# A transformer stack of 48 layer-batches: stages in a new order, and the next layer's weights loaded in pieces

### What does this kernel compute?

```python
# DIM = 128, DEPTH = 6, HEADS = 16, DIM_HEAD = 64, WINDOW = 32, DIM_INNER = 341
def attn_layer(x, Wqkv, qs, ksc, Wo):
    q, k, v = jnp.split(x @ Wqkv, 3, -1)              # split into heads
    q = l2norm(q) * qs
    k = l2norm(k) * ksc
    q = q * cos * scale + rotate_half(q) * sin * scale
    k = k * cos * inv + rotate_half(k) * sin * inv
    out = local_attention(q, k, v)                    # own window and the one before it
    return out @ Wo

def ffn_layer(x, g, bln, W1, b1, W2, b2):
    mu = x.mean(-1, keepdims=True)
    var = ((x - mu) ** 2).mean(-1, keepdims=True)
    xn = (x - mu) / jnp.sqrt(var + 1e-05) * g + bln
    a, gate = jnp.split(xn @ W1 + b1, 2, -1)
    return a * jax.nn.gelu(gate, approximate=False) @ W2 + b2

for i in range(DEPTH):
    x = attn_layer(shift_tokens(x), Wqkv[i], q_scale[i], k_scale[i], Wo[i]) + x
    x = ffn_layer(shift_tokens(x), ln_g[i], ln_b[i], W1[i], b1[i], W2[i], b2[i]) + x
```

### What was edited?

All five engine lists are reordered and the slots are dealt out anew. "--" marks a stage of the unit two steps back, and the first and last steps are written out for that depth. w_qkv of the next layer comes in eight pieces, one per batch, between vb1 and vb2 on SyncE's list; w_o, w_1, w_2 and the small vectors get a semaphore each and are loaded after the last use of what they overwrite. Stages wait for just the weights that they use.

```diff
+PIECE = 3 * INNER // BATCH
...
+    def load_qkv(self, sp, io, l, half, piece):
+
+        columns = bass.ds(piece * PIECE, PIECE)
+        sp.dma_start(self.w_qkv[:, half, :, :].rearrange("p b n -> p (b n)")[:, columns],
+                     io["w_qkv"][l][:, columns]).then_inc(self.S["w_qkv"], 16)
...
 PE_ORDER = stages(
-    "q0 k0 qT3- kT3- r2- s3- vb2- k1 va2- kT0 q1 qT0 v0 r3- k2 va3- vb3- s0 q2 wo- qT1 r0 v1 kT1 centre- vb0 va0 "
-    "var- q3 v2 s1 k3 qT2 h0- kT2 h1- r1 h2- s2 vb1 v3 va1 y- ")
+    "qT2- v2- q3- r1- h0-- h1-- h2-- kT2- vb1- va1- v3- s2- k0 kT3- q0 qT3- y-- r2- s3- k1 vb2- va2- kT0 r3- q1 "
+    "vb3- qT0 k2 va3- v0 q2 s0 wo- r0 kT1 qT1 va0 vb0 centre- s1 var- k3 v1 ")
 DVE_ORDER = stages(
-    "rotate_q0 rotate_k0 norms0 s3- scale_k0 vb2- scale_q0 va2- rotate_k1 turn2- rotate_q1 va3- vb3- turn3- "
-    "norms1 s0 scale_q1 rotate_q2 residual- scale_k1 rotate_k2 norms2 vb0 va0 scale_k2 scale_q2 z- rotate_q3 s1 "
-    "rotate_k3 turn0 hid0- norms3 hid1- hid2- s2 scale_q3 vb1 va1 scale_k3 turn1 y- ")
+    "rotate_k1- turn2-- rotate_q1- vb3-- norms1- va3-- turn3-- scale_k1- scale_q1- s0- rotate_k2- rotate_q2- "
+    "residual-- va0- vb0- norms2- s1- scale_q2- z-- turn0- scale_k2- rotate_k3- rotate_q3- hid0-- hid1-- norms3- "
+    "hid2-- vb1- va1- turn1- scale_k3- s2- scale_q3- rotate_k0 rotate_q0 norms0 y-- s3- scale_k0 vb2- va2- "
+    "scale_q0 ")
 ACT_ORDER = stages(
-    "v3- square_q0 square_k0 qT3- kT3- r2- norm0 square_k1 kT0 exp3- qT0 square_q1 r3- v0 square_q2 norm1 "
-    "square_k2 exp0 shift- qT1 r0 kT1 square- norm2 v1 root- square_q3 v2 affine- square_k3 qT2 exp1 to_gelu- "
-    "gate0- kT2 gate1- r1 gate2- to_exp- norm3 next exp2 ")
+    "square_k0 kT3- square_q0 exp2- qT3- norm0 r2- exp3- square_k1 kT0 r3- square_q1 qT0 norm1 v0 square_q2 "
+    "square_k2 exp0 r0 shift- qT1 kT1 square- norm2 root- exp1 square_k3 v1 affine- qT2 to_gelu- square_q3 r1 "
+    "gate0- v2 gate1- gate2- kT2 to_exp- norm3 next v3 ")
 POOL_ORDER = stages(
-    "fold1- add_q1- add_k1- add_q2- fold2- add_k2- fold3- add_q3- add_k3- fold0 add_k0 add_q0 ")
+    "add_q0-- fold1-- add_k1-- add_q1-- add_q2-- fold2-- add_k2-- fold3-- add_k3-- add_q3-- fold0- add_k0- ")
 SP_ORDER = stages(
-    "vb0 vb1 vb2 vb3 ")
+    "vb0 vb1 weights vb2 vb3 ")
 
 
 SLOTS_OF = (
-    "q0 r2 vb2 q1 vb3 q2 r0 centre k3 r1 va1",
-    "kT3 s3 kT0 qT0 r3 va3 s0 qT1 kT1 va0 v2 qT2 kT2 s2 y",
-    "k0 va2 v0 wo v1 s1 h1 vb1",
-    "qT3 k1 k2 vb0 q3 h0 h2 v3",)
+    "qT2 r1 h1 va1 k0 r2 vb2 r3 qT0 va3 s0 r0 vb0 s1",
+    "h0 vb1 kT3 qT3 s3 va2 q1 v0 wo va0 k3",
+    "v2 kT2 v3 q0 kT0 vb3 q2 qT1 centre",
+    "q3 h2 s2 y k1 k2 kT1 v1",)
...
-                        batch = b if back == 0 or b is None else (BATCH - 1 if starts is not None else b - 1)
+                        batch = None if b is None else (b + BATCH - back) % BATCH
...
+            def next_weights(unit, batch, starts, layer):
+
+                ahead = (layer + 1) % DEPTH
+                if starts is not None:
+                    for kind in "qkv":
+                        wait(sp, kind + "_filled", unit, 0)
+                        passed(sp)
+                    sp.wait_ge(S["tables"], layer + 1)
+                    passed(sp)
+                    early.load_qks(sp, io, ahead, (layer + 1) % 2)
+                early.load_qkv(sp, io, ahead, (layer + 1) % 2, batch)
+
             def layer_end(it, l):
 
-                for kind in "qkv":
-                    wait(sp, kind + "_filled", it, 0)
-                    passed(sp)
-                sp.wait_ge(S["tables"], l + 1)
-                passed(sp)
-                early.load_qkv(sp, io, (l + 1) % DEPTH, (l + 1) % 2)
                 if not isinstance(l, int):
-
+                    wait(sp, "wo_filled", it - 1)
+                    early.load_o(sp, io, l)
+                    wait(sp, "h_filled", it - 1, NJ - 1)
+                    early.load_1(sp, io, l)
+                    wait(sp, "y_filled", it - 1)
+                    early.load_2(sp, io, l)
                     wait(sp, "y_read", it - 1)
-                    early.load_ff(sp, io, l)
+                    early.load_small(sp, io, l)
...
                     if n == 0:
-                        pe.wait_ge(S["w_" + kind], 16 * (layer + 1))
-                        passed(pe)
+                        wait_weights(pe, "qkv", unit)
...
                 elif kind == "wo":
-                    pe.wait_ge(S["w_ff"], 16 * W_FF * (unit // BATCH + 1))
-                    passed(pe)
+                    wait_weights(pe, "o", unit)
```

More of the change, by code:

```diff
@@ L66, in __init__ @@
         self.vb = sb("vb", [P, VTILES, 2, HEADS, VA])
[L67 to L83, removed]
+        self.S = {n: sem("ws_" + n) for n in ("const_loaded", "const_ready", "w_qkv", "qks_loaded", "w_o", "w_1", "w_2",
+                                              "w_small", "cleared", "mask_loaded", "kept", "fetched")}
@@ new lines, in load_o, with load_1, load_2, load_small @@
+    def load_o(self, sp, io, l):
+        sp.dma_start(self.w_o[:, :, :].rearrange("p c n -> p (c n)"), io["w_o"][l]).then_inc(self.S["w_o"], 16)
+    def load_1(self, sp, io, l):
+        sp.dma_start(self.w_1[:, :, :, :].rearrange("p a j n -> p (a j n)"), io["w_1"][l]).then_inc(self.S["w_1"], 16)
+    def load_2(self, sp, io, l):
+        sp.dma_start(self.w_2[:, :, :], io["w_2"][l].rearrange("(j p) n -> p j n", p=JW)).then_inc(self.S["w_2"], 16)
+    def load_small(self, sp, io, l):
+        sp.dma_start(self.b_1[:, :, :].rearrange("p a j -> p (a j)"), io["b_1"][l]).then_inc(self.S["w_small"], 16)
+        sp.dma_start(self.vec[:, :], io["vec"][l]).then_inc(self.S["w_small"], 16)
@@ L85, in kept, with load_qks @@
+    def load_qks(self, sp, io, l, half):
+        sp.dma_start(self.qks[:, half, :, :].rearrange("p a n -> p (a n)"), io["qk_scale"][l]).then_inc(self.S["qks_loaded"], 16)
+    def load_qkv(self, sp, io, l, half, piece):
+        columns = bass.ds(piece * PIECE, PIECE)
+        sp.dma_start(self.w_qkv[:, half, :, :].rearrange("p b n -> p (b n)")[:, columns],
+                     io["w_qkv"][l][:, columns]).then_inc(self.S["w_qkv"], 16)
     def kept(self):
@@ L121, in _ @@
             sp.dma_start(mask32[:, :, :], io["mask"]).then_inc(early.S["mask_loaded"], 16)
-            early.load_qkv(sp, io, 0, 0)
+            for piece in range(BATCH):
+                early.load_qkv(sp, io, 0, 0, piece)
+            early.load_qks(sp, io, 0, 0)
             sp.dma_start(early.rot[:, :, :, :], io["rot"]).then_inc(early.S["const_loaded"], 16)
-            early.load_ff(sp, io, 0)
+            early.load_o(sp, io, 0)
+            early.load_1(sp, io, 0)
+            early.load_2(sp, io, 0)
+            early.load_small(sp, io, 0)
         @block.gpsimd
@@ L623 @@
 SLOT = {(kind, n): k for k, names in enumerate(SLOTS_OF) for kind, n, _ in stages(names)}
-PROJECTIONS = [(kind, n) for kind, n, _ in PE_ORDER if kind in ("q", "k", "v")]
-ROTATIONS = [(kind, n) for kind, n, _ in DVE_ORDER if kind.startswith("rotate")]
+PROJECTIONS = [(kind, n) for kind, n, _ in sorted((x for x in PE_ORDER if x[0] in ("q", "k", "v")), key=lambda x: x[2])]
+FIRST_ROTATION = next((kind, n) for kind, n, _ in DVE_ORDER if kind.startswith("rotate") and n == 0)
 VTILES = 3
@@ L689, in windowed_stack @@
         VB_DMAS = [3] + [4] * (TPB - 1)
-        W_FF = 5
+        WEIGHT_DMAS = {"qkv": BATCH, "o": 1, "1": 1, "2": 1, "small": 2}
         CONSTS = 7
@@ L706, in wait_vb, with wait_weights @@
             eng.wait_ge(vb_ready[t], 16 * VB_DMAS[t] * (unit + 2))
[L708 to L712, removed]
+        def wait_weights(eng, name, unit):
+            eng.wait_ge(S["w_" + name], 16 * WEIGHT_DMAS[name] * (unit // BATCH + 1))
+            passed(eng)
         def slot(kind, n=0):
@@ L720, in units @@
         def units(eng, order, stage, layer_end=None):
+            deepest = max(back for _, _, back in order)
             def step(it, l, b, first, looped):
@@ L735, in step @@
                     layer_end(it, l)
-            step(0, 0, 0, 0, False)
             if order is PE_ORDER:
-                for first in range(1, RUN):
-                    step(first, 0, None, first, True)
+                for first in range(RUN):
+                    step(first, 0, None, first, False)
                 eng.addr_align(FETCH)
@@ L745, in units @@
             else:
-                with eng.Fori(1, BATCH) as b:
-                    step(b, 0, b, 1, True)
+                for first in range(max(deepest, 1)):
+                    step(first, 0, first, first, False)
+                with eng.Fori(max(deepest, 1), BATCH) as b:
+                    step(b, 0, b, deepest, True)
                 with eng.Fori(1, DEPTH) as l:
@@ L751, in units @@
                         step(l * BATCH + b, l, b, BATCH + 1, True)
-            step(DEPTH * BATCH, None, BATCH, DEPTH * BATCH, False)
+            for late in range(deepest):
+                step(DEPTH * BATCH + late, None, late, DEPTH * BATCH + late, False)
```

(38 more changed lines are left out.)

### What does the profiler show before the change?

The page is one execution under the profiler, slowest core; times in us unless marked ns, Lnnn a source line. Parts: engine busy times, 40 slices in busy tenths (PEclk is TensorE's granted clock), DMA queues, the critical chain, the costliest instruction groups (busy, mean ns, idle before and its releaser), DMA issues. The chain is left out here.

```text
span 3806.1 us, 123350 instructions
## 1 busy us (share of the span) xinstructions
PE 3546.5 (93%) x51360; PEld 2001.1 (53%) x51360; DVE 3233.6 (85%) x3696; ACT 2526.1 (66%) x3409; POOL 1558.0 (41%) x926
## 2 busy tenths in 40 slices
PE   5999879899999999999999999999999999999997
PEld 2333245555555555555555555555555555555554
DVE  7999778788888888888888888888888889888895
ACT  4888757667666666666766667667666666666764
POOL 4333144344434444434444434344444434444341
PEclk7999989999999999999999999999999999999999
DMA  2000011111121111121111111111211111211112
GB/s 69 2 1 1 23 44 34 28 27 34 29 61 34 27 34 28 37 58 27 34 28 34 50 38 34 28 29 38 55 34 29 27 40 27 62 29 27 37 30 62
DMA packets 60833, 130.63 MB, mean 34 GB/s; under 512 B 16004, under 2 KB 31880, under 8 KB 60424
## 3 DMA queue, kind: packets, MB, share of 16 engines
q1 hardware_dynamic: 60424, 124.06, 13.4%
HBM read 23.58 MB, written 4.19 MB: 7 GB/s over the span
## 5 line engine op out<-in xcount | busy, mean ns | idle before, releaser
L798 POOL TENSOR_TENSOR half_sq<-sq 128x1024 f32<-128x1024 f32 x192 | 500.9, 2609 | 1541.9 <-ACT sq L933 1531.9
L1072 PE MATMUL slot<-w_qkv,xs 128*128 (+1 forms) x2304 | 1102.7, 608 | 25.6 <-issue 17.3
L803 POOL TENSOR_TENSOR cosq<-cosq,sinq 128x1024 f32<-128x1024 f32 x384 | 902.2, 2366 | 368.7 <-DVE sinq L843 368.7
L933 ACT ACTIVATE sq<-slot 128x1024 f32<-128x1024 f32 x384 | 392.0, 1021 | 405.3 <-PE slot L1072 405.3
L1072 PEld LDWEIGHTS slot<-w_qkv,xs 128*128 128x128 f32 x2304 | 411.2, 192 | 432.2 <-issue 423.5
L841 DVE TENSOR_TENSOR cosq<-slot,table 128x1024 f32<-128x1024 f32 x384 | 467.7, 1218 | 143.4 <-ACT sq L933 133.1
L869 DVE TENSOR_TENSOR qk<-cosq,ry 128x1024 f32<-128x1024 f32 x384 | 517.8, 1359 | 11.6 <-ACT ry L990 9.5
L843 DVE TENSOR_TENSOR sinq<-slot,table 128x1024 f32<-128x1024 f32 x384 | 465.8, 1213 | 0.0
L1023 PEld LDWEIGHTS slot<-ident,qk 128*128 128x128 f32 x3072 | 349.5, 141 | 215.0 <-issue 125.3
L1023 PE MATMUL slot<-ident,qk 128*128 128x128 f32 x3072 | 396.1, 275 | 36.4 <-DVE qk L869 32.2
L1053 PE MATMUL slot<-vb,probT 128*32 128x130 f32 x6144 | 327.7, 280 | 16.9 <-issue 10.6
(11 more groups left out here) (123 smaller groups left out, 4940.6 us busy)
## 6 DMA issues: line engine op xcount, KB each, us to landing
vb<-va SPq DMA_DIRECT2D x720, 130.0 KB, 2.3
w_qkv<-in_w_qkv SPq DMA_DIRECT2D x21, 512.0 KB, 5.3
w_o<-in_w_o SPq DMA_DIRECT2D x6, 512.0 KB
w<-in_w SPq DMA_DIRECT2D x6, 342.0 KB
res<-in_x SPq DMA_DIRECT2D x4, 512.0 KB, 5.3
out<-w_qkv SPq DMA_DIRECT2D x8, 256.0 KB, 3.2
kept<-res SPq DMA_DIRECT2D x1, 1536.0 KB, 6.2
w<-in_w SPq DMA_DIRECT2D x6, 171.0 KB
```

The source lines that it names most:

```text
L798: nc.gpsimd.tensor_tensor(half_sq[:, :, :], squares[:, :, 0, :], squares[:, :, 1, :], ALU.add).then_inc(S["folded"], 1)
L803: nc.gpsimd.tensor_tensor(cosq[:, side], cosq[:, side], sinq[:, side], ALU.add).then_inc(S["qk"[side] + "_added"], 1)
L933: nc.scalar.activation(sq[:, "qk".index(name)].rearrange("p h d -> p (h d)"), flat(name, n), ACT.Square).then_inc(S[name + "_squared"], 1)
L1072: last = nc.tensor.matmul(slot(kind, n)[:, i, :], xs[:, n * P:(n + 1) * P], w_qkv[:, (0 if layer is None else layer) % 2, "qkv".index(kind ...
```

### How long did it take before?

| What | Value |
|---|---|
| median of three runs | 3822.78 us (3821.67 to 3823.15) |
| the profiled execution's span | 3806.1 us |
| TensorE busy (PE) | 3546.5 us, 93% |
| VectorE busy (DVE) | 3233.6 us, 85% |
| ScalarE busy (ACT) | 2526.1 us, 66% |
| GpSimd busy (POOL) | 1558.0 us, 41% |
| PE busy, 2000 to 2500 us | 477.51 us of 500, granted clock 0.99 |
| DVE busy, 2000 to 2500 us | 430.48 us of 500 |
| DMA, whole span | 34 GB/s |

### What was expected?

TensorE was taken to bound the kernel, with only its gaps to win: 3822.8 - 37 (waits for other engines) - 13 (spread weight loads) = 3773 us, rounded up to 3775 us, range 3735 to 3825.

### What happened to the run time?

The edit saved 3.0% of the run time.

The kernel after takes 3707.65 us (median of four runs, 3704.72 to 3712.64), against 3822.23 us before (median of four): a ratio of 0.9703, interval 0.969 to 0.9716, or 115 us less.

What follows compares the result with a forecast made beforehand.

Steps and rivals of the forecast that it cites:

- TensorE bounds the stack, and only its gaps can be won: Whole stack: TensorE's busy share is over 94%, all operations stay, so only gaps between its instructions can change.
- The waits for other engines give three quarters of 50 us, 37 us, because y now stands ahead of kT0: TensorE's gaps ending on another engine, 50.1 us from 600 to 3700 us: about 37 us won.
- The two waits named: On TensorE: kT0's 0.99 us for VectorE's scaled keys should mostly go, the 0.34 us ahead of s3 should shrink.
- Weights in pieces give 13 us: At five layer starts, spread weight loads cut TensorE's 4.75 us gap by 2.63 us each, 13 us.
- The smaller gap of 2.12 us stays: TensorE's gap without a releaser, 2.12 us four batches after a layer's start without the load burst, is left by spread loads.
- Filling and draining take as long as before: At the start and end of the stack, filling and draining still take about two batch lengths.
- The rival forecast: Tighter slots chain TensorE to VectorE at k1, vb2, r3: net 1 us more per batch, 3871 us; slower had chance 0.20.

### Why was the prediction wrong?

It gave 3775 us (3735 to 3825); the kernel took 3707.65 us, 115 us less than the 3822.23 us before. **The main cause of the gain is that TensorE stops far less for its own instructions.** In the timelines a batch of the kernel before, from one wo to the next, takes 68.16 us on average and 66.2 us where TensorE never stops; after, 65.80 and 65.4 us. Over 48 batches what the stops cost fell from 2.0 to 0.4 us each, some 77 us, and the undisturbed batch by 0.75 us, some 36 us; together 113 of the 115 us. The 77 us are not gaps alone: TensorE's clock was at its lower level for 37.5 us from 600 to 3600 us before, mostly next to the longest stops, and for 3.4 us after, which is worth some 17 us (an estimate at half speed). That division is read from the traces; no run shows the old order without stops.

- *TensorE bounds the stack, and only its gaps can be won.* Right in the main: there are 51,360 matmuls in both, and of the 103.5 us between the profiled spans 73 are gaps. The other 30 us are busy time, part of it slower running at the lower clock, which the prediction left out.
- *The waits for other engines give three quarters of 50 us, 37 us, because y now stands ahead of kT0.* The two waits named went, the longer one from 21.2 us to a single 2.8 us, but others took their place: h1 waits for ScalarE to read its slot (18.3 us), v0 for VectorE and k0 for ScalarE (25.8 us), and with the rest the recurring waits come to 54.4 us, against 50.1 us before, when stops had hidden some of them. Only in batches without a stop did they fall, from 1.6 to 1.1 us each. That the undisturbed batches lost 36 us, near the 37, is therefore luck. With y alone moved under the old order, kT0's wait for VectorE vanished, yet q0 waited 1.7 us for its slot and the kernel took 3842.1 us, against 3802.7 us without that move; with va1 in another slot, q0 waited 1.1 us for xs, its input buffer, and it took 3825.0 us. Of both losses a longer gap at the end of the loop body (below) is the larger part. The undisturbed batch stayed at 66.2 us or rose to 66.8. The 36 us belong to the lists and slots taken together; which pair of stages carries them isn't settled.
- *Weights in pieces give 13 us: the stop at a layer's start falls from 4.75 us to the 2.12 us of other places.* Right. With the new loading alone under the old order the kernel took 3802.7 us, 10 to 24 us less, and the longest stop in the scores fell from 5.1 to 2.3 us.
- *The smaller gap of 2.12 us stays.* **This is the step that failed.** The prediction took gaps without a releaser for a fixed cost and counted only the part that the burst had added. They made 84 us of TensorE's idle time from 600 to 3700 us in the kernel before, more than all waits for other engines (50 us), and the new order left 17 us of them. The stops inside a stage lie exact multiples of 256 instructions apart, one packet of the instruction queue (16.4 KB), and the three costliest come where TensorE had worked off 256 instructions in 2.0 to 2.6 us, less than the next packet needed. The old order puts the instruction-dense stages side by side (s3 and vb2; vb3 and s0; s2 and vb1, with va1 close by), the new one puts a projection, wo or var behind each s, which fits this. Scores have 130 matmul records in 1.7 us, a projection 4 in as much time. No run moves these stages one by one; but at three places of the loop body the new order lost 0.4 to 1.0 us per batch to stops, and the old one at two places 1.8 to 3.0 us.
- *The end of the loop body wasn't looked at.* Before, 11 gaps, one per body, cost 17.3 us ahead of the first projection, 7.7 of them where the loop is entered. After, the body begins with a transpose, and there is one gap, 5.5 us at the entry, and none at the ten branches. With y taken from the end of the old body, so that va1's 32 short matmuls ended it, the 11 gaps came to 46.8 us. The traces show why. In the kernel before and in that run alike, the new body's first matmul comes 4.1 to 4.6 us after the branch. Where y is still queued then, TensorE has work for 3.3 us of it; with va1 alone it has 0.7 us; in the kernel after, var, k3 and v1 last until the transpose begins, 4.0 to 4.4 us after the branch.
- *Filling and draining take as long as before.* Right: the first wo comes at 565.9 us in place of 568.5, and the end 43.6 us after the last wo in place of 40.6.

The place of the code alone moves these stops. With the loop body 240 instructions further on, the old kernel took 3854.0 us; with it 56 and 104 further on, the new one took 3731.0 and 3739.1 us, its undisturbed batch unchanged at 65.4 to 65.5 us. So some 23 to 36 us of the gain hang on where the new order's blocks happen to end; at each place tried the new order was still over 70 us faster than the kernel before.

The rival forecast, that tighter slots would chain TensorE to VectorE at k1, vb2 and r3, didn't happen there; v0 alone waits 0.17 us per batch in this way. Such a chain did come when y was moved without a new slot plan.

### What carries over to other kernels?

When an engine with many short instructions shows gaps with no releaser, first look whether each starts at a constant distance from another engine's work; if so, it is an ordinary wait that the profile couldn't name. Then count the engine's instructions between the others: gaps at one fixed interval are the engine waiting for its program, and the place of the code, or the order of dense and sparse stages, is the lever. Stretches of several hundred tiny matmuls want long matmuls between them and behind them at the loop's branch. A stage that fills one wait may be covering two others (a PSUM slot, a single input buffer), so move it together with the slots, and read what the engine waits for afterwards.

### What did the runs show of the hardware?

Instruction delivery was a cost of TensorE's main loop: 7.2 us per body of 7,905 instructions at five places before, 0.9 us at one place after. The next packet was there some 2.9 to 3.7 us after a stretch began at quiet places (stretches of 2.0 us and stops of 0.9 to 1.7 us), 4.4 to 4.9 us right after the vb3 copies, and up to 8 us when a layer's weights were in the DMA queues (2.6 us and a stop of 5.35); these sums are estimates from the trace's rows.

The branch at the loop's end cost from nothing that shows (after) to 3.8 us per body (y taken from the end). In the old order the new body's first matmul came 4.1 to 4.6 us after the branch, with a packet of the instruction queue 1.0 us after it; how much of this shows depended on the matmuls still queued, 3.3 us with y last and 0.7 us with va1 last. The Trainium skill, "Runtime: NRT & Kernel Launch", section "Instruction fetch mechanics", says that a taken branch to a target outside the two-page window at hand forces a fetch of it before execution goes on; that packet and the gap of 3.34 us at a body's end agree, and the new kernel's loop shows that the cost can vanish behind work already issued.

TensorE's granted clock fell to its lower level next to long stops: in the kernel before it did so in six of the eleven loop bodies, for example from 1373.3 us on, after a stop of 2.12 us that ended at 1371.69 us. In the kernel after, whose stops inside a stage lasted at most 1.1 us in the loop's bodies, it did not fall there after 725 us until 3639 us.
